# The experts' two layers: three f32r products of split operands in place of one fp32 product

## The edit

Each operand of the two layers is split into a high part, which is its value rounded to f32r by a ScalarE copy, and a low part, the difference of the two. Three products (high-high, high-low, low-high) are summed in PSUM where one fp32 product stood. ScalarE makes all high parts; DVE makes the low parts of both weight matrices and of the slot features; GpSimd makes those of the hidden blocks, two blocks at a time. The split operands of the weights and of the hidden layer have one buffer each (`w1p`, `w2p`, `hidp`), that of the slot features two. The second layer's result moves to one PSUM bank for each half of the tile, and its loop runs over hidden blocks outside and halves inside. The weights' loads also wait for the splits, by semaphores.

The products are taken in the order `PARTS = ((0, 0), (0, 1), (1, 0))`, which the kernel already has.

```diff
@@ -1372,6 +1372,7 @@
         x = S.sb("x", [P, NTILE, D])
         xn = S.sb("xn", [P, NTILE, D])
         xT = [S.sb(f"xT{i}", [P, DC, T]) for i in range(2)]
+        NPAIR = FC // 2
         zero = S.sb("zero", [P, D])
         aff = S.sb("aff", [P, NTE]); eq = S.sb("eq", [P, NTE]); own = S.sb("own", [P, NTE]); ownb = S.sb("ownb", [P, NTE], BF16)
         best = S.sb("best", [P, NTILE]); pick = S.sb("pick", [P, NTILE]); alpha = S.sb("alpha", [P, NTILE])
@@ -1386,8 +1387,9 @@
         small = [S.sb(f"small{i}", [P, FC + 2 * DC]) for i in range(2)]
         b2 = [S.sb(f"b2_{i}", [P, D]) for i in range(2)]
         xs = [S.sb(f"xs{i}", [P, SUB, D]) for i in range(2)]
-        xsT = [S.sb(f"xsT{i}", [P, DC, TS]) for i in range(2)]
-        hid = [S.sb(f"hid{i}", [P, FC, TS]) for i in range(2)]
+        xsT = S.sb("xsT", [P, DC, TS]); xsTp = [S.sb(f"xsTp{i}", [P, 2, DC, TS], F32R) for i in range(2)]
+        hid = S.sb("hid", [P, FC, TS]); hidp = S.sb("hidp", [P, 2, FC, TS], F32R)
+        w1p = S.sb("w1p", [P, 2, DC, FF], F32R); w2p = S.sb("w2p", [P, 2, FC, D], F32R)
         ys = [S.sb(f"ys{i}", [P, SUB, D]) for i in range(2)]
         bank = S.ps("bank", [P, 8, BLK])
 
@@ -1403,6 +1405,8 @@
         s_w1 = [S.sem(f"first_weights_loaded{i}") for i in range(2)]; s_w2 = [S.sem(f"second_weights_loaded{i}") for i in range(2)]
         s_sm = [S.sem(f"small_weights_loaded{i}") for i in range(2)]; s_xs = [S.sem(f"slots_loaded{i}") for i in range(2)]
         s_t = S.sem("slots_transposed"); s_xg = S.sem("slot_features_ready")
+        s_w1h = S.sem("first_weights_high"); s_w1l = S.sem("first_weights_split"); s_w2h = S.sem("second_weights_high"); s_w2l = S.sem("second_weights_split")
+        s_xh = S.sem("slot_features_high"); s_xl = S.sem("slot_features_split"); s_hh = S.sem("hidden_high"); s_hl = S.sem("hidden_split")
         s_h = S.sem("hidden_ready"); s_ra = S.sem("relu_by_act"); s_rv = S.sem("relu_by_dve")
         s_o = S.sem("slot_result_ready"); s_ys = S.sem("slot_result_biased"); s_yd = [S.sem(f"slot_result_stored{i}") for i in range(2)]
         s_g = [S.sem(f"gathered{i}") for i in range(NGR)]; s_f = S.sem("final_steps"); s_fsd = S.sem("final_deviation_ready")
@@ -1465,12 +1469,14 @@
             def tile(j, turn, i, following, second):
                 if second:
                     e = expert_of(j + 2)
+                    hold(sp, s_w1l, j + 1, s_passed)
                     sp.wait_ge(s_ra, 4 * j + 4)
                     hold(sp, s_rv, 4 * j + 4, s_passed)
                     load_first(e, i)
-                hold(sp, s_ys, j + 1, s_passed)
+                hold(sp, s_ys, j + 2, s_passed)
                 sp.dma_start(result_d[bass.ds(j * TS, TS), :].rearrange("(n p) d -> p n d", p=P), ys[i][:, :, :]).then_inc(s_yd[i], 16)
                 if second:
+                    hold(sp, s_w2l, j + 1, s_passed)
                     load_second(e, i)
 
             slot_tiles(sp, tile)
@@ -1493,6 +1499,8 @@
                                              in_=xn[:, t, :], in_offset=None).then_inc(s_sc, 16)
             pool.wait_ge(s_sc, 16 * NTILE)
 
+            pool.sem_inc(s_hl, NPAIR)
+
             def load_slots(j, i):
                 pool.dma_start(xs[i][:, :, :], sorted_d[bass.ds(j * TS, TS), :].rearrange("(n p) d -> p n d", p=P)).then_inc(s_xs[i], 16)
 
@@ -1505,6 +1513,10 @@
                 if second:
                     hold(pool, s_t, j + 1, s_passed_pool)
                     load_slots(j + 2, i)
+                for n in range(NPAIR):
+                    f = slice(2 * n, 2 * n + 2)
+                    pool.wait_ge(s_hh, NPAIR * j + n + 1)
+                    nc.gpsimd.tensor_tensor(out=hidp[:, 1, f, :], in0=hid[:, f, :], in1=hidp[:, 0, f, :].bitcast(F32), op=ALU.subtract).then_inc(s_hl, 1)
 
             slot_tiles(pool, tile)
 
@@ -1527,13 +1539,43 @@
             act.wait_ge(s_best, 1)
             nc.scalar.activation(alpha[:, :], best[:, :], ACT.Sigmoid).then_inc(s_alpha, 1)
 
+            def high_first(j, turn, i):
+                act.wait_ge(s_w1[i], 16 * turn + 16)
+                nc.scalar.copy(w1p[:, 0, :, :], w1[i][:, :, :]).then_inc(s_w1h, 1)
+
+            def high_second(j, turn, i, first=False):
+
+                act.wait_ge(s_w2[i], 32 * turn + 32)
+                if first is False:
+                    act.wait_ge(s_o, SUB * j)
+                nc.scalar.copy(w2p[:, 0, :, :], w2[i][:, :, :]).then_inc(s_w2h, 1)
+
+            def high_hidden(j, n):
+                act.wait_ge(s_ra if n < 2 else s_rv, 4 * j + 2 * (n % 2) + 2)
+                nc.scalar.copy(hidp[:, 0, 2 * n:2 * n + 2, :], hid[:, 2 * n:2 * n + 2, :]).then_inc(s_hh, 1)
+
             def tile(j, turn, i, following, second):
                 act.wait_ge(s_sm[i], 16 * turn + 16)
+                act.wait_ge(s_hl, NPAIR * j + NPAIR)
                 for f in range(FC // 2):
                     if f % 2 == 0:
                         act.wait_ge(s_h, 4 * j + f // 2 + 1)
-                    nc.scalar.activation(hid[i][:, f, :], hidden_bank(f), ACT.Relu, bias=small[i][:, f:f + 1]).then_inc(s_ra, 1)
-
+                    nc.scalar.activation(hid[:, f, :], hidden_bank(f), ACT.Relu, bias=small[i][:, f:f + 1]).then_inc(s_ra, 1)
+                    if f == 2:
+                        high_hidden(j, 0)
+                high_hidden(j, 1)
+                high_hidden(j, 2)
+                high_hidden(j, 3)
+                if following:
+                    high_first(j + 1, turn + i, 1 - i)
+                    act.wait_ge(s_xg, j + 2)
+                    nc.scalar.copy(xsTp[1 - i][:, 0, :, :], xsT[:, :, :]).then_inc(s_xh, 1)
+                    high_second(j + 1, turn + i, 1 - i)
+
+            high_first(0, 0, 0)
+            act.wait_ge(s_xg, 1)
+            nc.scalar.copy(xsTp[0][:, 0, :, :], xsT[:, :, :]).then_inc(s_xh, 1)
+            high_second(0, 0, 0, True)
             slot_tiles(act, tile)
             for gr in range(NGR):
                 act.wait_ge(s_f, (gr + 1) * (3 * GRP + 1))
@@ -1634,25 +1676,42 @@
                 dve.wait_ge(s_sm[i], 16 * turn + 16)
                 dve.wait_ge(s_t, j + 1)
                 for c in range(DC):
-                    ins = nc.vector.tensor_scalar(xsT[i][:, c, :], bank[:, 4 + i, c * TS:(c + 1) * TS], small[i][:, FC + c:FC + c + 1],
+                    ins = nc.vector.tensor_scalar(xsT[:, c, :], bank[:, 4 + i, c * TS:(c + 1) * TS], small[i][:, FC + c:FC + c + 1],
                                                   small[i][:, FC + DC + c:FC + DC + c + 1], ALU.mult, ALU.add)
                 ins.then_inc(s_xg, 1)
 
+            def low_first(j, i):
+                dve.wait_ge(s_w1h, j + 1)
+                nc.vector.tensor_tensor(out=w1p[:, 1, :, :], in0=w1[i][:, :, :], in1=w1p[:, 0, :, :].bitcast(F32), op=ALU.subtract).then_inc(s_w1l, 1)
+                dve.wait_ge(s_xh, j + 1)
+                nc.vector.tensor_tensor(out=xsTp[i][:, 1, :, :], in0=xsT[:, :, :], in1=xsTp[i][:, 0, :, :].bitcast(F32), op=ALU.subtract).then_inc(s_xl, 1)
+
+            def low_second(j, i):
+                dve.wait_ge(s_w2h, j + 1)
+                nc.vector.tensor_tensor(out=w2p[:, 1, :, :], in0=w2[i][:, :, :], in1=w2p[:, 0, :, :].bitcast(F32), op=ALU.subtract).then_inc(s_w2l, 1)
+
             def tile(j, turn, i, following, second):
+                dve.wait_ge(s_hl, NPAIR * j + NPAIR)
                 for f in range(FC // 2, FC):
                     if f % 2 == 0:
                         dve.wait_ge(s_h, 4 * j + f // 2 + 1)
-                    nc.vector.tensor_scalar(hid[i][:, f, :], hidden_bank(f), small[i][:, f:f + 1], 0.0, ALU.add, ALU.max).then_inc(s_rv, 1)
+                    nc.vector.tensor_scalar(hid[:, f, :], hidden_bank(f), small[i][:, f:f + 1], 0.0, ALU.add, ALU.max).then_inc(s_rv, 1)
                 if following:
                     gain_shift(j + 1, turn + i, 1 - i)
+                    low_first(j + 1, 1 - i)
                 dve.wait_ge(s_w2[i], 32 * turn + 32)
                 dve.wait_ge(s_yd[i], 16 * turn + 16)
-                dve.wait_ge(s_o, j + 1)
                 for n in range(SUB):
-                    ins = nc.vector.tensor_tensor(out=ys[i][:, n, :], in0=bank[:, 6 + i, n * D:(n + 1) * D], in1=b2[i][:, :], op=ALU.add)
+                    dve.wait_ge(s_o, SUB * j + n + 1)
+                    ins = nc.vector.tensor_tensor(out=ys[i][:, n, :], in0=bank[:, 6 + n, 0:D], in1=b2[i][:, :], op=ALU.add)
                 ins.then_inc(s_ys, 1)
-
+                if following:
+                    low_second(j + 1, 1 - i)
+
+            dve.sem_inc(s_ys, 1)
             gain_shift(0, 0, 0)
+            low_first(0, 0)
+            low_second(0, 0)
             slot_tiles(dve, tile)
 
 
@@ -1721,24 +1780,28 @@
                 ins.then_inc(s_t, 1)
 
             def tile(j, turn, i, following, second):
-                pe.wait_ge(s_w1[i], 16 * turn + 16)
-                pe.wait_ge(s_xg, j + 1)
+                pe.wait_ge(s_w1l, j + 1)
```

(25 more changed lines are left out.)

## The program it belongs to

```python
def _L1_ffn_ref(input_features, centroids, ln_g, ln_b, w1, b1, w2, b2):
    E, D, F = (8, 256, 1024)
    x = input_features.reshape(-1, Df)
    aff = x @ centroids.T
    assign = jnp.argmax(aff, axis=1)
    order = jnp.argsort(assign)
    xs = x[order]
    es = assign[order]
    alpha = jax.nn.sigmoid(jnp.take_along_axis(aff[order], es[:, None], axis=1))
    ...
    for e in range(nE):
        h = _layernorm(xs, ln_g[e], ln_b[e])
        h = jax.nn.relu(h @ w1[e].T + b1[e])
        ye = xs + h @ w2[e].T + b2[e]
        y = y + jnp.where((es == e)[:, None], ye, 0.0)
    out_sorted = alpha * y + (1.0 - alpha) * xs
    ...
```

## The kernel as it stood

| What | Value |
|---|---|
| time, median of 3 runs | 2327.38 us (2324.2 to 2330.73) |
| the profiled execution | 2342.73 us, span 2341.1 us |
| TensorE matmul busy, all stages | 1853.6 us (79%) |
| DVE, ScalarE, GpSimd busy | 1256.3, 970.1, 503.6 us |
| experts' first layer (L1728), TensorE | 165.5 us |
| experts' second layer (L1739), TensorE | 162.7 us |
| 2060 to 2090 us: TensorE / weight loads / DVE / ScalarE / GpSimd | 30.00 / 26.43 / 6.82 / 3.36 / 1.44 us, granted clock 1.00 |

### Its profile

One profiled execution on the slowest core, in us unless ns is written; L12 is line 12 of the kernel. 1 busy time (PEld: TensorE's weight loads), 2 busy tenths in 40 slices (PEclk: granted clock), 3 DMA queues, 4 the chain that ended last, 5 costly groups with the idle time before them and its releaser, 6 DMA issues. The chain is left out here.

```text
span 2341.1 us, 29284 instructions
## 1 busy us (share of the span) xinstructions
PE 1853.6 (79%) x10370; PEld 1238.0 (53%) x10370; DVE 1256.3 (54%) x2124; ACT 970.1 (41%) x2057; POOL 503.6 (22%) x471
## 2 busy tenths in 40 slices
PE   6837999999999059277648999999999437999990
PEld 3414555565554058255424565555554336888880
DVE  3547777766763565335465766766663331222225
ACT  2312766766666025234205666666666100111111
POOL 2330001001010257424211112223123144000005
PEclk9856999999999569679858999999999558999995
DMA  5886332332410523457693333342410534655534
GB/s 173 252 206 107 72 67 51 92 85 50 102 25 19 164 77 106 140 178 224 218 162 73 70 80 84 80 102 65 113 39 19 198 130 128 198 199 189 189 123 144
DMA packets 162979, 280.64 MB, mean 120 GB/s; under 512 B 18480, under 2 KB 100048, under 8 KB 162864
## 3 DMA queue, kind: packets, MB, share of 16 engines
q1 hardware_dynamic: 146448, 237.83, 37.4%
q0 software_dynamic: 10704, 33.30, 4.7%
q10 hardware_dynamic: 5712, 8.00, 1.7%
HBM read 180.49 MB, written 95.96 MB: 118 GB/s over the span
## 5 line engine op out<-in xcount | busy, mean ns | idle before, releaser
L779 ACT ACTIVATE at_probs<-at_bank 128x512 f32<-128x512 f32 (+3 forms) x1536 | 695.1, 493 | 473.8 <-PE at_bank L935 453.8
L824 DVE TENSOR_REDUCE at_mx<-at_bank 128x2 f32<-128x1024 f32 (+3 forms) x640 | 695.6, 1115 | 248.0 <-PE at_bank L895 153.4
L935 PE MATMUL at_bank<-at_qst,at_kst 128*128 128x512 f32 (+3 forms) x1536 | 528.1, 392 | 42.7 <-DMA at_qst<-at_sh 29.2
L895 PE MATMUL at_bank<-at_kst,at_qst 126*128 126x512 f32 (+3 forms) x1536 | 421.2, 373 | 89.7 <-DMA at_qst<-at_page 35.2
L935 PEld LDWEIGHTS at_bank<-at_qst,at_kst 128*128 128x128 f32 x1536 | 271.5, 190 | 319.6 <-ACT at_probs L779 254.3
L895 PEld LDWEIGHTS at_bank<-at_kst,at_qst 126*128 126x128 f32 x1536 | 264.8, 200 | 152.4 <-issue 66.1
L950 PE MATMUL at_bank<-at_probs,at_vaug 128*32 128x512 f32 (+3 forms) x3072 | 329.0, 501 | 0.7
L732 POOL TENSOR_SCALAR at_xr<-at_xr,at_mv,at_rstd 128x256 f32<-128x256 f32 x64 | 77.2, 1222 | 591.1 <-DVE at_rstd L812 591.1
L746 POOL TENSOR_SCALAR_AFFINE_SELECT at_probs<-at_probs 128x512 f32<-128x512 f32 x128 | 81.4, 636 | 501.5 <-ACT at_probs L779 501.5
L1535 ACT ACTIVATE moe_hid<-moe_bank,moe_small 128x256 f32<-128x256 f32 x92 | 38.6, 471 | 338.2 <-PE moe_bank L1728 338.2
L1728 PE MATMUL moe_bank<-moe_xsT,moe_w 128*128 128x256 f32 x736 | 165.5, 384 | 1.2 <-DVE moe_xsT L1637 1.2
(11 more groups left out here) (187 smaller groups left out, 1893.5 us busy)
## 6 DMA issues: line engine op xcount, KB each, us to landing
moe_w<-e_w1T SPq DMA_DIRECT2D x23, 1024.0 KB, 5.7
moe_w<-e_w2T SPq DMA_DIRECT2D x23, 1024.0 KB, 5.6
qk_parts<-pj_nat SPq DMA_DIRECT2D x64, 256.0 KB
v_parts<-pj_values SPq DMA_DIRECT2D x8, 2048.0 KB, 8.5
at_qst<-qk_parts SPq DMA_DIRECT2D x64, 256.0 KB
at_kst<-qk_parts SPq DMA_DIRECT2D x64, 256.0 KB
qk_parts<-pj_nat SPq DMA_DIRECT2D x32, 512.0 KB, 5.6
at_vaug<-v_parts SPq DMA_DIRECT2D x26, 512.0 KB, 6.5
```

The lines of the kernel that those rows point to most:

```text
L779: nc.scalar.activation(probs[:, s % 3, j, off:], bank[:, e % 3, off:], ACT.Exp, scale=SCALE).then_inc(s_ex, 1)
L824: nc.vector.tensor_reduce(out=into, in_=src[:, :, 0:nj * w].rearrange("p b (n w) -> p b n w", n=nj), axis=AX.X, op=ALU.max).then_inc(s_rd, 1)
L895: ins = nc.tensor.matmul(dst[:, par, a * w:a * w + w], qst[G % NBUF][0:RMAX, j, qt * P:(qt + 1) * P], kst[G % NBUF][0:RMAX, j, c * BLK:c * ...
L935: nc.tensor.matmul(bank[:, e % 3, off:], kst[G % NBUF][:, j, kt * P:(kt + 1) * P], qst[G % NBUF][:, j, qb * BLK + off:(qb + 1) * BLK], sta ...
```

## Timing with the edit

Faster: a run takes 1.2% less time than it did.

The kernel with the change takes 2301.40 us (median of 4, 2297.08 to 2306.79) against 2329.06 us before (median of 4, 2324.20 to 2331.16). The ratio on record is 0.9875, with a 95% interval from 0.9851 to 0.9898; the two medians by themselves differ by 27.7 us, a ratio of 0.988.

The account below looks back on a forecast made before the run. TensorE bounds the experts' tiles, with the chain of splits just above it at 12.8 us. Saving 32 us over 23 tiles, less 4 at the start and 4 for waits, gives 24 net: 2303 us, between 2287 and 2322.

Parts of the forecast that it names:

- TensorE's own work per tile: Experts' tiles: two layers of 5.99 us plus 0.60 for the transposes, about 12.6 us on TensorE.
- The price itself: Experts' layers: 48 f32r products of 256 columns take 5.99 us, as in the mixture of depths.
- The chain of the splits: Between first layers: relu, copies, subtractions and semaphores 6.8 us, plus first layer 5.99, 12.8 us, just above TensorE's 12.6.
- The half microsecond set aside for semaphores: In the chain between first layers: about half a microsecond added to 6.3 us of steps, giving 6.8.
- The gain of the tiles: All 23 experts' tiles on the path that sets the end: about 23 x 1.4 = 32 us saved.
- waits between tiles: Experts' loop: another 4 us allowed for waits that the chain leaves between tiles.
- The loss at the start: Ahead of the first tile: DVE's two subtractions follow the first transposes; with the last tile's copies, some 4 us come back.
- The way to a slower kernel: DVE's large subtractions at GpSimd's pace, about 5.2 us: chain 15.8 us per tile, time about 2367 us; chance of slower 0.07.

## Afterwards

### Why the total came out near the prediction, and which of its terms missed

The kernel was said to go from 2327 us to 2303 and went to 2301.4. The main cause is the one that was named: TensorE bounds the experts' 23 tiles, and three f32r products of 256 columns take less of its time than one fp32 product (48 of the former 6.0 us, 16 of the latter 7.07). Tiles came 14.26 us apart before. With all splits kept and fp32 products put back, the kernel took 2345.2 us and its tiles 14.25 us each; with the f32r products it takes 2301.4 and 12.43. So the products are worth 43.8 us, and everything else in the change costs 16.9 us (2345.2 less 2328.3, the median of the kernel before beside those runs), most of it ahead of the first tile: there the time from the first transposes to the first layer was 15.28 us with fp32 products, against 2.26 before the change.

- **TensorE's own work per tile**, said to be 12.6 us, measured 12.17. Durations of groups were added (two of 5.99 and one of 0.60), but neighbouring groups overlap in the records: the second layer's starts 0.36 us after the transposes', which last 0.60. The price itself, about 6.0 us for 48 products, was read from the mixture-of-depths stage and is what the experts show.
  - The Trainium skill, "FP8 and Floating Point Precision", section "TensorE Precision Notes", has true fp32 as four passes through the array. By that, three single passes would be three quarters of the 7.07 us of an fp32 layer, an estimate of 5.3. The trace shows 6.0, and it decides: the gain is 1.1 us a layer.
- **The chain of the splits**, said to take 12.8 us from one first layer to the next and to end just after TensorE's work, takes 12.43 and does end just after: TensorE waits 0.26 us in every tile after the first for the features' low part. The steps came in the order forecast, at 0.88, 0.62, 1.90, 2.29 and 0.68 us. Only the 2.29, of DVE's large subtraction, had been an estimate, 2.2, drawn from 0.44 us at 256 columns and 0.685 at 512, and it came near by luck: the 0.44 is half of a pair whose records overlap. One alone takes 0.48, and with 0.48 the same straight line gives 1.9. The half microsecond set aside for semaphores was not needed, as the gaps come to 0.07 net. That there is no room was shown from both sides. With DVE's subtraction for the first weights made twice, the kernel took 2374.0 us, with TensorE idle 2.58 us per tile. With that split cut in halves, the idle time went and the tiles came 12.23 us apart.
- **The gain of the tiles** was therefore undersized: 32 us, less 4 for waits between tiles, were forecast; 43.75 us were measured from the first layer of the first tile to the last bias sum. From tile to tile 1.83 us are saved (14.26 less 12.43) where 1.4 was reckoned (14.26 less 12.8 is 1.46), and the 12.43 already hold the only wait that came, 0.26 us.
- **The loss at the start** was the step that failed most: 4 us were set aside for the first tile's splits, and 12.83 were lost. DVE's first large subtraction took 12.23 us and not 2.3, because GpSimd was doubling all tokens (13.87 us) just then. DVE finished 2.16 us after GpSimd, which fits that nearly all its work was done once GpSimd was through. With the doubling on ScalarE the same instruction took 2.28 us, the first layer started 5.14 us after the transposes in place of 15.09, and the kernel took 2292.6 us. So without the doubling beside it the loss would have been 2.9 us (5.14 less 2.26), within the 4.
  - The Trainium skill, "SBUF — State Buffer", section "Who interferes with whom", says that a DVE instruction with two inputs in SBUF contends with a GpSimd instruction that reads SBUF, and that the later one waits. The trace agrees: 12.23 us beside the doubling, 2.28 without it.
- **The way to a slower kernel** that was named, DVE's large subtractions running slowly beside GpSimd, came true only ahead of the first tile, and there by far more than the 5.2 us assumed for it. In the loop GpSimd's last subtraction of a tile ends at 2098.54, and DVE's large one begins at 2098.66, just behind ScalarE's copy of the first weights, so the two do not meet. Where cutting the split in halves made them overlap, DVE's two halves took 2.95 us in place of 2.42.

So the tiles gained about 16 us more than the 28 forecast and the start lost about 9 more than the 4; the net of 30.9 us in the traces (27.7 in the medians) stands near the 24 forecast because the two errors have opposite signs. That closeness is luck.

### What to carry to other kernels

When work is spread over more engines, read the first pass through the loop apart from the steady state: an old instruction that was harmless before (here a 13.9 us doubling on GpSimd) may stand beside a new one and hold it up (12.23 us in place of 2.28). A chain of helpers that ends a quarter of a microsecond after the bottleneck engine costs little (0.26 us a tile here), but it has no room: what is added to it is paid in full, and more if the idle time lets TensorE's clock fall (here 3.15 us a tile for 2.3 added). To price a switch of products, put the old products back and leave all the preparation in place.

### What the runs showed of the hardware

A DVE subtraction of 128x2048 with both inputs in SBUF takes 2.29 us alone and took 12.23 us when it was issued 3.8 us into a GpSimd addition of 13.87 us, while DVE's gain and shift from PSUM, 0.54 us each, ran at their usual speed beside the same addition. The wait came to nearly the whole rest of GpSimd's instruction, which itself took 13.87 us with and without the subtraction beside it. TensorE's granted clock stayed at 1.00 with 0.26 us idle per tile, but with 2.58 us idle it fell to 0.50 for about three microseconds in part of the tiles (first layer 7.48 us) and not in others (5.98 us). At a granted clock of 1.00, 48 f32r products of 256 columns took 5.99 us and 16 fp32 ones 7.07.
